# Two gated layers on one core: layer 0's heads in pairs on the partition halves, a bias in one product, and a new written order

### What does this kernel compute?

```
# layer 0: cross attention, 16 heads of 8, no softmax
q, k, v = (LN(x) @ Wq.T + bq), (ctx @ Wk.T + bk), (ctx @ Wv.T + bv)   # split in heads
qn, kn  = q / |q|, k / |k|                     # per head
out     = ((qn @ kn.T) ** 2) @ v               # per head, 64 x 64 scores
x       = x + tanh(g_xattn[0]) * (out @ Wo.T + bo)
# layer 0: gated feed-forward, width 352, inputs and weights rounded to fp4 by blocks of 16
x       = x + tanh(g_ffn[0]) * down(silu(gate(LN(x))) * up(LN(x)))
# layer 1: masked cross attention, one head
x       = x + tanh(g_xattn[1]) * softmax(where(mask, -1e9, q @ k.T) / sqrt(128)) @ v
# layer 1: transformer block on s = LN(x): attention with 16 heads of 8, LN, and 8 experts
gates   = softmax(h @ gW + gb);  w = the two largest gates, else 0
ff      = sum over e of w[e] * (relu(h @ W1[e] + b1[e]) @ W2[e] + b2[e])
x       = x + tanh(g_ffn[1]) * LN(h + ff)
```

### What was edited?

Layer 0 takes layer 1's form. The values are made for each sequence and each half `h` of the heads on the partition half h, so that a pair of heads lies on the two partition halves; the scores (`paired`) are made with products of half the width, twice as many; the values' product keeps its count (16 of 128x32 by 64 a tile); its result has all heads of a token in one column, and the output projection is four full products with woT, which needs one transpose and no spreading by VectorE. The experts' weights are transposed at once (32 rows: tile and expert), and b2 lies four times in b2_s, in block form with zeros, so that one product of 512 columns does e_bias. b2_s is zeroed by GpSimd, for which SyncE waits by the new semaphore p_b2. The order texts of all five engines are written anew. The fillers fall from 462 to 399.

```diff
-        wo2 = sb("wo2", [4, P])
+        woT = sb("woT", [P])
-        b2_s = sb("b2_s", [P])
+        b2_s = sb("b2_s", [T, P])
-        vz0 = sb("vz0", [T * Q4, Q4, 48])
+        vz0 = sb("vz0", [TB * Q4, 2, 32])
-        oX = sb("oX", [T, 2, S])
+        oT0 = sb("oT0", [N])
...
-                    sp.dma_start(b2_s[0:E, :], b2).then_inc(ld_e, 16)
+                    sp.wait_ge(p_b2, 1)
+                    for t in range(T):
+                        sp.dma_start(b2_s[E * t:E * t + E, t, :], b2).then_inc(ld_e, 16)
...
+                pl.memset(b2_s[:], 0.0).then_inc(p_b2, 1)
...
                 def a_wo(g, k):
-                    copy(wo2[:], A1[:].rearrange("p (w n) -> p w n", w=4)).then_inc(free["A1"], 1)
+                    copy(woT[:], A1[:, 0:P]).then_inc(free["A1"], 1)
...
                 def a_kv(g, k):
                     for t in range(T):
-                        last = mm(of(g, "A2")[:, 2 * P * t:2 * P * t + 2 * P], cT[:, g % 2, P * t:P * t + P],
-                                  w0T[:, 1:3, :].rearrange("p w n -> p (w n)"))
+                        mm(of(g, "A2")[:, P * t:P * t + P], cT[:, g % 2, P * t:P * t + P], w0T[:, 1, :])
+                    for tb in range(TB):
+                        for h in range(2):
+                            last = mm(of(g, "A2")[64 * h:64 * h + 64, 512 + S * tb:512 + S * tb + S], cT[:, g % 2, S * tb:S * tb + S],
+                                      w0T[:, 2, :].rearrange("p (r h d) -> p r h d", h=2, d=HD)[:, :, h, :])
...
+                def paired(R, t, stationary, moving, rows_):
+                    for r in rows_:
+                        rng = slice(32 * r, 32 * r + 32)
+                        at = 512 * (r % 2) + 256 * (r // 2)
+                        for b in range(2):
+                            tb = 2 * t + b
+                            for h in range(2):
+                                last = mm(R[64 * h:64 * h + 64, at + 2 * S * b:at + 2 * S * b + 2 * S],
+                                          stationary[rng, S * tb:S * tb + S],
+                                          moving[rng, tb].rearrange("p (q h) s -> p q h s", h=2)[:, :, h, :])
+                    return last
...
-                    scores(of(g, "A2"), t, of(g, "kT0"), of(g, "hT0"), (0, 1)).then_inc(p_row0, 1)
+                    paired(of(g, "A2"), t, of(g, "kT0"), of(g, "hT0"), (0, 1)).then_inc(p_row0, 1)
...
                 def a_o0(g, k):
                     for t in range(T):
-                        for w in range(2):
-                            for b in range(2):
-                                last = mm(of(g, "A2")[64 * b:64 * b + 64, P * t:P * t + P], of(g, "oX")[:, t, w, :], wo2[:, 2 * b + w, :],
-                                          w == 0, w == 1)
+                        last = mm(of(g, "A2")[:, P * t:P * t + P], of(g, "oT0")[:, P * t:P * t + P], woT[:])
...
                 def s_gt(g, k):
-                    for t in range(T):
-                        last = pe.transpose(B2[0:E, 512 + P * t:512 + P * t + P], wgt[:, g % 2, t, :], ident[:])
+                    pe.transpose(B2[0:T * E, 512:512 + P], wgt[:, g % 2].rearrange("p t e -> p (t e)"), ident[:])\
...
                 def e_bias(g, k):
-                    for t in range(T):
-                        last = mm(Y[:, P * t:P * t + P], wT[0:E, P * t:P * t + P], b2_s[0:E, :])
-                    last.then_inc(full["Y"], 1)
+                    mm(Y[:], wT[0:T * E, :], flat(b2_s[0:T * E])).then_inc(full["Y"], 1)
...
     "TensorE": """
-        w.20:0 a_ctx:0 w.5:0 a_w:0 w.16:0 a_ctx:1 a_kv:0 a_wo:0 w.27:0 a_n1t:0 w.23:0 a_q:0 w.29:0 f_wd:0 w.11:0
-        a_kv:1 w.10:0 a_kt:0 a_qt:0 w.22:0 a_s0.0:0 a_sh.0:0 w.8:0 a_s0.1:0 a_sh.1:0 a_av.0:0 a_n1t:1 a_s0.2:0
+        w.20:0 a_w:0 a_wo:0 w.9:0 a_ctx:0 w.8:0 a_kv:0 a_ctx:1 w.15:0 a_n1t:0 w.5:0 a_q:0 w.49:0 a_kt:0 a_qt:0
+        a_kv:1 w.8:0 a_s0.0:0 a_sh.0:0 w.7:0 a_s0.1:0 a_sh.1:0 a_av.0:0 a_s0.2:0 a_sh.2:0 a_av.1:0 a_n1t:1 a_s0.3:0
...
     "ScalarE": """
-        a_ctx:0 a_w:0 a_wo:0 a_n1:0 f_wm:0 a_n1t:0 a_sq:0 f_wd:0 a_ctx:1 a_kt:0 a_qt:0 a_s0.0:0 a_n1:1 a_s0.1:0
+        a_wo:0 a_ctx:0 a_w:0 a_n1:0 a_n1t:0 a_sq:0 f_wm:0 a_ctx:1 a_kt:0 a_qt:0 a_s0.0:0 a_s0.1:0 a_n1:1 a_s0.2:0
...
     "VectorE": """
-        a_n1:0 a_w:0 f_w.0:0 f_w.1:0 f_w.2:0 f_w.3:0 c_mask:0 f_w.4:0 a_k:0 f_w.5:0 a_q:0 f_w.6:0 a_l2.0:0 f_w.7:0
+        a_n1:0 a_k:0 a_w:0 f_w.0:0 f_w.1:0 f_w.2:0 f_w.3:0 a_q:0 f_w.4:0 a_l2.0:0 a_l2.1:0 a_l2.2:0 a_l2.3:0
...
     "SyncE": """
-        c_m:0 a_c:0 a_x:0 c_m:1 a_c:1 l_1:0 l_e:0 a_x:1 a_c:2 c_m:2 a_x:2 a_c:3 a_x:3 c_m:3 a_c:4 a_x:4 a_x:5 c_m:4
+        a_c:0 l_1:0 a_x:0 c_m:0 a_x:1 a_c:1 a_c:2 a_x:2 l_e:0 c_m:1 a_c:3 a_x:3 c_m:2 c_m:3 a_c:4 a_x:4 a_c:5 c_m:4
```

More of the change, by code:

```diff
@@ L1284 @@
-        c_n3t:4 s_o4:3 c_q1:4 e_hid.8:2 c_s:4 f_gu.2:5 e_hid.9:2 e_out.3:2 e_hid.10:2 c_pt:4 f_gu.3:5 c_av:4 a_qt:6
-        e_out.4:2 a_kt:6 s_n5t:3 e_hid.11:2 a_s0.0:6 s_gate:3 a_sh.0:6 e_hid.12:2 c_kv:5 e_hid.13:2 a_s0.1:6
-        e_out.5:2 a_sh.1:6 a_ctx:7 s_n4t:4 s_gt:3 e_hid.14:2 e_out.6:2 s_k4:4 a_av.0:6 a_s0.2:6 a_av.1:6 s_v4:4
-        a_sh.2:6 s_q4:4 e_hid.15:2 a_av.2:6 s_s.0:4 a_s0.3:6 s_sh.0:4 a_sh.3:6 e_out.7:2 a_av.3:6 f_qht:5 s_s.1:4
-        f_qhu:5 s_sh.1:4 a_o0:6 e_hid.0:3 s_t.0:4 f_dn:5 e_bias:3 a_kv:7 s_s.2:4 e_hid.1:3 s_sh.2:4 a_q:7 e_hid.2:3
@@ L1309 @@
[L1309 to L1310 removed]
+        w.20:0 a_w:0 a_wo:0 w.9:0 a_ctx:0 w.8:0 a_kv:0 a_ctx:1 w.15:0 a_n1t:0 w.5:0 a_q:0 w.49:0 a_kt:0 a_qt:0
+        a_kv:1 w.8:0 a_s0.0:0 a_sh.0:0 w.7:0 a_s0.1:0 a_sh.1:0 a_av.0:0 a_s0.2:0 a_sh.2:0 a_av.1:0 a_n1t:1 a_s0.3:0
+        a_sh.3:0 a_av.2:0 a_av.3:0 a_q:1 a_o0:0 w.29:0 f_w:0 f_wd:0 w.37:0 f_qxt:0 w.5:0 f_gu.0:0 w.13:0 f_gu.1:0
@@ new lines @@
+        a_av.1:2 a_av.2:2 a_sh.3:2 s_s.1:0 s_sh.1:0 a_av.3:2 w.6:0 a_o0:2 a_ctx:3 s_t.0:0 w.8:0 s_s.2:0 s_av.0:0
+        s_sh.2:0 a_kv:3 a_q:3 s_t.1:0 w.7:0 f_qht:1 f_qhu:1 s_av.1:0 s_s.3:0 s_sh.3:0 w.5:0 f_dn:1 w.8:0 s_t.2:0
+        w.8:0 s_av.2:0 s_t.3:0 w.8:0 s_av.3:0 f_qxt:2 w.5:0 a_n1t:4 f_gu.0:2 s_o4:0 c_n3t:1 w.5:0 c_q1:1 a_qt:3
+        c_s:1 w.4:0 f_gu.1:2 w.13:0 f_gu.2:2 c_pt:1 w.5:0 c_av:1 f_gu.3:2 s_n5t:0 c_kv:2 a_kt:3 a_ctx:4 e_hid.0:0
+        s_gate:0 a_s0.0:3 e_hid.1:0 s_n4t:1 a_sh.0:3 s_k4:1 e_hid.2:0 s_v4:1 a_s0.1:3 a_sh.1:3 a_av.0:3 s_gt:0
@@ new lines @@
+        s_q4:1 a_av.1:3 a_s0.2:3 s_s.0:1 a_sh.2:3 s_sh.0:1 e_hid.3:0 e_bias:0 a_s0.3:3 a_sh.3:3 s_s.1:1 a_av.2:3
+        s_sh.1:1 a_av.3:3 e_out.0:0 a_o0:3 e_hid.4:0 s_t.0:1 e_out.1:0 f_qht:2 s_s.2:1 s_sh.2:1 s_av.0:1 a_kv:4
+        f_qhu:2 e_hid.5:0 s_t.1:1 a_q:4 e_out.2:0 s_av.1:1 s_t.2:1 e_hid.6:0 f_dn:2 e_hid.7:0 s_s.3:1 f_qxt:3
+        e_hid.8:0 s_av.2:1 s_sh.3:1 e_hid.9:0 f_gu.0:3 e_out.3:0 s_t.3:1 f_gu.1:3 s_av.3:1 e_hid.10:0 f_gu.2:3
+        e_out.4:0 s_o4:1 c_n3t:2 e_hid.11:0 c_q1:2 a_kt:4 a_qt:4 c_s:2 e_hid.12:0 e_out.5:0 f_gu.3:3 a_n1t:5 c_pt:2
@@ new lines @@
+        e_hid.13:0 c_av:2 e_out.6:0 s_n5t:1 c_kv:3 a_ctx:5 e_hid.14:0 a_s0.0:4 a_sh.0:4 s_gate:1 e_hid.15:0 a_s0.1:4
+        a_av.0:4 a_sh.1:4 s_n4t:2 e_hid.0:1 e_out.7:0 s_k4:2 s_gt:1 a_s0.2:4 a_av.1:4 s_v4:2 a_sh.2:4 e_hid.1:1
+        s_q4:2 a_av.2:4 a_s0.3:4 s_s.0:2 a_sh.3:4 s_sh.0:2 e_hid.2:1 f_qht:3 a_av.3:4 s_s.1:2 s_sh.1:2 f_qhu:3
+        e_hid.3:1 a_o0:4 e_bias:1 s_t.0:2 f_dn:3 s_s.2:2 s_sh.2:2 a_kv:5 e_out.0:1 s_av.0:2 s_t.1:2 a_q:5 e_hid.4:1
+        s_av.1:2 s_t.2:2 e_out.1:1 e_hid.5:1 s_s.3:2 s_sh.3:2 c_n3t:3 e_hid.6:1 c_q1:3 e_out.2:1 e_hid.7:1 c_s:3
@@ new lines @@
+        f_qhu:4 s_av.0:3 a_kv:6 s_t.1:3 a_q:6 e_hid.2:2 f_dn:4 s_av.1:3 s_t.2:3 e_out.0:2 e_hid.3:2 s_av.2:3 s_s.3:3
+        s_sh.3:3 e_hid.4:2 a_n1t:7 e_hid.5:2 e_out.1:2 s_t.3:3 f_qxt:5 e_hid.6:2 s_av.3:3 f_gu.0:5 e_out.2:2
+        e_hid.7:2 f_gu.1:5 c_n3t:4 s_o4:3 c_q1:4 e_hid.8:2 c_s:4 f_gu.2:5 e_hid.9:2 e_out.3:2 e_hid.10:2 f_gu.3:5
+        c_pt:4 a_qt:6 c_av:4 e_out.4:2 s_n5t:3 e_hid.11:2 a_kt:6 s_gate:3 e_hid.12:2 a_s0.0:6 a_sh.0:6 c_kv:5
+        e_out.5:2 a_ctx:7 s_n4t:4 e_hid.13:2 a_s0.1:6 a_sh.1:6 a_av.0:6 s_gt:3 s_k4:4 e_hid.14:2 e_out.6:2 a_s0.2:6
@@ new lines @@
+        s_v4:4 a_sh.2:6 s_q4:4 e_hid.15:2 a_av.1:6 s_s.0:4 a_s0.3:6 s_sh.0:4 a_sh.3:6 e_out.7:2 a_av.2:6 s_s.1:4
+        a_av.3:6 s_sh.1:4 f_qht:5 e_hid.0:3 f_qhu:5 a_o0:6 s_t.0:4 f_dn:5 e_bias:3 a_kv:7 s_av.0:4 s_s.2:4 s_sh.2:4
+        e_hid.1:3 a_q:7 e_hid.2:3 s_t.1:4 e_out.0:3 e_hid.3:3 s_av.1:4 s_t.2:4 e_hid.4:3 e_out.1:3 s_s.3:4 s_sh.3:4
+        c_n3t:5 e_hid.5:3 c_q1:5 f_qxt:6 e_hid.6:3 c_s:5 s_av.2:4 f_gu.0:6 s_t.3:4 e_out.2:3 s_av.3:4 e_hid.7:3
+        f_gu.1:6 e_hid.8:3 s_o4:4 e_hid.9:3 c_pt:5 f_gu.2:6 c_av:5 e_out.3:3 f_gu.3:6 e_hid.10:3 c_kv:6 a_qt:7
@@ L1397 @@
[L1397 to L1405 removed]
+        f_qh.2:0 f_qh.3:0 f_qh.4:0 f_qh.5:0 f_qh.6:0 f_qh.7:0 a_o0:1 f_n2:1 c_kv:0 f_dn:0 c_n3:0 f_qx.0:1 f_qx.1:1
```

332 lines of the change are left out of this document (151 added, 181 removed).

### What does the profiler show before the change?

How to read it: one execution, slowest core, us unless ns; L and a number is a source line. 1 busy time by engine, 2 the same in 40 slices (tenths; PEclk the granted TensorE clock), 3 DMA queues, 4 the chain that set the end, 5 groups by cost and what they waited for, 6 DMA issues and landing times.

```text
span 742.0 us, 18995 instructions
## 1 busy us (share of the span) xinstructions
PE 693.6 (93%) x7998; PEld 497.9 (67%) x7998; DVE 536.1 (72%) x1150; ACT 412.1 (56%) x680; POOL 213.1 (29%) x544
## 2 busy tenths in 40 slices
PE   6988899998999999999999999999999999998983
PEld 5867586586567766766777667666776677666652
DVE  3806667898789777997888887888778765555522
ACT  1444546655755776648565666576646465634331
POOL 7012051065123313342335213060513134003302
PEclk8999999999999999999999999999999999999998
DMA  4430001000000000100000000000000000000000
GB/s 121 125 92 1 2 15 37 2 2 16 2 23 16 1 2 2 38 15 2 9 15 16 1 2 2 23 2 10 10 7 2 2 15 2 1 2 2 15 14 15
DMA packets 23971, 12.65 MB, mean 17 GB/s; under 512 B 6408, under 2 KB 23376, under 8 KB 23888
## 3 DMA queue, kind: packets, MB, share of 16 engines
q1 hardware_dynamic: 21840, 10.51, 5.2%
q10 hardware_dynamic: 2048, 0.94, 0.5%
HBM read 9.35 MB, written 2.10 MB: 15 GB/s over the span
## 4 chain that ended last, share of the span: by engine, by line
PE 75%; DVE 13%; ACT 4%; POOL 4%; issue 2%; DMA 1%; POOLq 0%; DVEq 0%
PE B L909 17%; PE A L909 17%; PE Y L909 16%; PE H L909 14%; PE B L1155 4%; PE B L913 2%; PE H L918 2%; PE A L913 2%; ACT pool L423 1%; DMA cin<-in_ctx_dram 1%; ACT xn L428 1%; POOL hs L344 1%; DVE stats L633 1%; PE A L1051 1%; DVE pool L886 1%
## 5 line engine op out<-in xcount | busy, mean ns | idle before, releaser
L909 PE MATMUL H<-xmT,w_s 128*128 128x512 f32 x256 | 137.1, 617 | 7.0 <-ACT pool L423 7.0
L423 ACT ACTIVATE pool<-H,b_s 128x512 f32<-128x512 f32 x128 | 87.6, 684 | 92.5 <-PE H L909 92.2
L334 POOL TENSOR_TENSOR hs<-stats 128x4 f32<-128x4 f32 x48 | 13.9, 289 | 429.8 <-DVE stats L633 429.7
L909 PEld LDWEIGHTS Y<-w_s,pool 128*128 128x128 f32 x1024 | 121.2, 192 | 21.0 <-issue 17.6
L909 PE MATMUL Y<-w_s,pool 128*128 128x128 f32 x1024 | 127.0, 277 | 2.3 <-DVE pool L886 1.4
L886 DVE SCALAR_TENSOR_TENSOR pool<-Y,wgt,pool 128x128 f32<-128x128 f32 x256 | 71.9, 343 | 52.4 <-PE Y L909 52.1
L909 PEld LDWEIGHTS H<-xmT,w_s 128*128 128x128 f32 x256 | 39.3, 189 | 32.5 <-ACT pool L423 18.0
L918 PE MATMUL H<-ident 128*128 128x128 f32 x462 | 58.1, 278 | 1.7 <-POOL ident L321 1.7
L827 DVE TENSOR_REDUCE mx<-B 128x16 f32<-128x1024 f32 x32 | 39.1, 1222 | 24.3 <-PE B L909 24.2
L918 PEld LDWEIGHTS H<-ident 128*128 128x128 f32 x462 | 52.6, 143 | 5.1 <-issue 2.7
L344 POOL TENSOR_TENSOR hs<-hs,mhalf 128x4 f32<-128x4 f32 x48 | 50.2, 1046 | 3.8
(11 more groups left out here) (225 smaller groups left out, 1345.3 us busy)
## 6 DMA issues: line engine op xcount, KB each, us to landing
xin<-in_x_dram SPq DMA_DIRECT2D x8, 256.0 KB, 3.0
out_dram<-xb SPq DMA_DIRECT2D x8, 256.0 KB, 2.4
cin<-in_ctx_dram SPq DMA_DIRECT2D x7, 256.0 KB, 3.6
min_<-in_mask_BxSxS_ik_dram SPq DMA_DIRECT2D x8, 128.0 KB, 2.8
w_s<-in_L_ffn_W_dram SPq DMA_DIRECT2D x1, 1024.0 KB
cin<-in_ctx_dram ACTq DMA_DIRECT2D x1, 256.0 KB, 4.2
hh<-in_L_ffn_w_down_dram ACTq DMA_DIRECT2D x1, 176.0 KB, 4.3
hh<-in_L_ffn_w_gate_dram ACTq DMA_DIRECT2D x2, 64.0 KB, 5.6
```

The costliest lines, as they stand in the source:

```text
L334: pl.tensor_tensor(w[:, 0], st[:, :, 1], st[:, :, 4], ALU.subtract)
L423: return act.activation(dst, source, f, **kw)
L909: return pe.matmul(o, l, r, start=start, stop=stop)
```

### How long did it take before?

| | |
|---|---|
| median of 3 runs | 744.6 us (743.43 to 747.91) |
| the profiled execution | 744.32 us |
| its span, first to last instruction | 742.0 us |
| mean granted TensorE clock | 0.988 |
| instructions | 18995, of them 7998 products and as many weight loads on TensorE |
| stretches | 0 to 188.5 us: until the first expert product (e_hid.0:0); to 690.7 us: until group 7's first one; to 742 us: the end |

### Did it help?

Change in run time: -1.2%.

Changed kernel: 735.89 us, median of 8 executions (735.28 to 740.82). Kernel before, beside it: 745.84 us, median of 8 (743.0 to 749.25). Ratio 0.9879, 95% interval 0.9848 to 0.9911: 1.2% faster, 10 us. Forecast were 733 and a range of 725 to 747. The five other executions lie between 735.28 and 735.91 us, at a mean granted clock of 0.978 to 0.980. The profiled one took 740.18 us (span 738.3) at 0.973 and is one of three near 740 us; what separates the two kinds is the first thing that the experiments had to find.

The account below looks back on a forecast made before the run. TensorE's work was taken to bound the kernel from 188.5 to 690.7 us. Terms of -8.5 behind 188.5 us and -3 ahead made -11.5 on a 742.0 span, 730.5; with 2.3 and 0.3 added, 733 us, range 725 to 747.

Parts of the forecast that it names:

- the forecast's case: Whole kernel: the time comes out near the forecast, at 729 to 738 us; chance 0.50.
- three signs that were to make it wrong: A scores half over 0.75 us, TensorE's idle time behind e_hid.0:0 doubled, or group 0's a_s0 no earlier than 38.5 us.
- The output projection, s_gt and e_bias: Behind 188.5 us: projection -5.1 us (five groups), one weights transpose for four -2.6 (eight groups), bias product zero.
- Keys and values: a_kv: 0.89 us for keys plus 1.08 for values against 1.73, +0.24 a group, +1.0 us over four groups behind 188.5.
- its upper bound: Keys and values: +0.4 us a group if a border between shapes inside the stage costs time.
- The scores: Twice the products at half the columns make the same stream: +0.01 us a half, +0.4 over 40 halves behind 188.5 us.
- strips one behind the other: Rival, scores: the second row strip's products wait for the first's, +0.44 us a half, 754 us; chance 0.10.
- The order: Behind 188.5 us: fewer borders between full and narrow stages -6.8, more adjacent pairs waiting +3.5, net -3.3 us.
- the 1.1 that the forecast kept back: Behind 188.5 us: -8.5 taken of -9.6, since time saved just ahead of places where TensorE already idles is not won.
- the returned waits: Rival: engines keep their written order and most of the saving turns into waits, 742 us (738 to 748); chance 0.24.
- Ahead of 188.5 us: The start: only group 0's chain counts, with fewer fillers and shorter steps; -3 us, bounds 0 and -7.
- The rival that the start shrinks with its fillers: Start: cut fillers are time that passes no more, -7 us ahead of 188.5 and -9.6 behind, 728 us; chance 0.16.

Follow-up runs that it names:

- gt_back: fill2 with alternating strips and fillers inside two waits near 490 us (728.80 us), but weights turned by four transposes and bias by four products again: 732.64 us.
- again: The changed kernel run once more, unaltered, with a profile of its own: 737.52 us, ratio 0.9875 to the kernel before.
- form_only: The changed kernel's computations with the five engine orders of the kernel before: 741.5 us, ratio 0.9934 to the kernel before.
- fill: The changed kernel with 96 more filler transposes at six places where TensorE stood idle in the start: 732.94 us, ratio 0.9812 to the kernel before.
- fill2: fill with 45 more filler transposes, ahead of stages of groups 0 and 1 that wait for ScalarE: 731.13 us, ratio 0.9771 to the kernel before.
- nofill: The changed kernel with all 399 filler transposes taken out, nothing else: 745.78 us, ratio 1.001 to the kernel before.
- order_only: The kernel before's computations with the changed kernel's orders, but for one move on VectorE: 752.2 us, ratio 1.0047 to the kernel before.
- split: fill with 19 of the 24 adjacent pairs of score halves taken apart by swaps with a full stage: 740.25 us, 7.3 above fill.
- alternate: fill with the two row strips of a paired score half alternating product by product in the program: 731.82 us, 1.1 under fill.
- before_fill: The kernel before with 95 more filler transposes where TensorE stood idle in its start: 743.9 us, ratio 0.9938 to the kernel before.

### Why the prediction held, and where it was off

**The time.** 733 were forecast, 735.9 measured, and the forecast's case (729 to 738) came out. Before, measured beside the changed kernel, took 745.8 where the sum started from 744.6, so the change itself was forecast at -11.5 and came out at -10.0. The steps behind it were not all right, and the time was met in part because what they missed is small against the range. Of the three signs that were to make it wrong none appeared: halves at 0.61 us (0.75), TensorE busy 97.5% of the stretch behind 188.5 us, group 0's a_s0 at 36.7 us or earlier (38.5).

**The output projection, s_gt and e_bias** came nearly as priced: -4.8 for -5.1, -2.5 for -2.6, and -0.4 for 0 in e_bias; that such time counts in full gt_back shows.

**Keys and values** stand at the bound or just over it: 2.17 us in place of 1.97 (+1.4 over four groups for +1.0). The border between shapes inside the stage, which the prediction named as its upper bound and did not take, is there, and one beside it: where no narrow stage stood beside it, a_kv of group 1 took 2.07 (30.87 to 32.94 in the timeline of again). Shown is the size, not the split.

**The scores.** 0.61 us a half, +0.018 where +0.01 was taken: 0.7 us in place of 0.4 over 40 halves. The slower rival ("strips one behind the other", 754) is out. The prediction had already read the eight records in 0.66 us as against program order; but those four products lie on four different tiles, and could start in their order, pass beside pass. It is the new form, with four products of one strip ahead of the other's, that speaks against it, by 0.61 us for 16 records.

**The order** is where most of the shortfall behind e_hid.0:0 stands (-6.0 for -8.5), with 0.8 us in a_o0, s_gt and a_kv beside it. The unit prices were right: a full product costs 0.86 us among full ones, 0.95 or 0.96 with one narrow neighbour and 1.04 to 1.06 between two (e_hid), in both kernels, and a pair's wait is 0.79 less 0.61. But the row of all other stages gave -3.8 for -5.7. TensorE's idle time outside the pairs rose by 1.4 us (8.6 to 10.0) for the 1.1 that the forecast kept back, so the borders, priced at -6.8, gave -5.2 at most; which of them gave less is not shown. The net of -3.3 looks right, for with the new forms the orders are worth 3.4 us at the upper clock, but that is luck in part: it was to come from borders alone and whatever the forms, and with the old forms it is 0.6. The prediction looked for the returned waits as a rival (742). They are real, 2.5 us of idle time in form_only, and the new order takes most of them away again. In all TensorE's idle time did not double, which the prediction had named as its limit: 12.4 us for 8.7.

**Ahead of 188.5 us**, -3 was right in its chain and wrong in what it left out. Group 0's scores start at 33.96 us in again and at 36.73 in the first profile, for 38.52; e_hid.0:0 at 186.6 and 191.0 for 188.6. The sum priced fillers as time that passes or doesn't pass, and never as what holds the clock up; with 63 of them gone, the two profiled executions of the changed kernel ran the start at 0.92 and 0.94 for 0.97. One profile can mislead here: form_only's, with all 462, had 0.94 too. Over whole executions the fillers show more clearly: the mean clock was 0.975 to 0.991 with the old orders (before and form_only), 0.962 to 0.982 with the new orders and their 399, 0.980 to 0.991 with fill's 495, and 0.936 to 0.948 with none. With the clock at 1.00 the start is 7.3 us shorter than before's: 181.3 us in fill2. The rival that the start shrinks with its fillers got the sign wrong; nofill shows it. The same thing hit the middle in the profiles of form_only, order_only, split, fill2, alternate, before_fill and nofill, where no filler stood.

What stays open: why one execution keeps the clock behind a wait of 2.87 us and the next one loses it; why the waits at 490 us cost the clock in fill2 and split and not in the changed kernel's profiles; and why the wait of 0.47 us ahead of e_out.4:2 cost it in form_only and not in before. Each kernel has one profile, again the only repetition.

### What carries over to other kernels?

Filler on an engine with a gated clock is part of the schedule: before cutting it, look at the granted clock of each stretch behind a wait, and where the bank of the filler is taken, put the filler into the waiting stage's own bank. When stages get shorter, price their new order by the waits that they open on the engines beside, not by borders alone: the forms gave 2.6 us under the old order and 5.4 under the new one, both with the clock's part taken off. And profile more than one execution where times fall into clusters; the first profile here told of a loss in the start that the next one did not have.

### What did the runs show of the hardware that was not expected?

Behind the same wait of 2.87 us the granted clock was 0.50 in one execution and 1.00 in the next. Two waits of 1.1 and 0.8 us, 18 us apart, ahead of narrow stages were followed by 0.50 in some runs; the same narrow stages stayed at 1.00 with filler in those waits. A border to a narrow stage costs a full one 0.10 us, but a narrow one nothing: scores between full stages and a_av in any place take the same 0.59 and 0.58 us, and scores between narrow ones are shorter (0.48 us for a half of before). And two strips' products stream beside each other even with four of one queued ahead: 0.61 us, 0.60 when they alternate.
